# Local blocks: residual states kept staggered by one column between the channel halves

## The edit

The channels 64 to 127 of y and z are stored one column further right than the channels 0 to 63, so that a shifted tile is one slice of all 128 partitions. GpSimd copies this slice to xs in one instruction, between its two operations on q; VectorE's copies are gone. The MLP's mean and centring read z itself, with no zs. What writes a state, namely the layer norm ahead of the blocks, the sum with the attention's projection (line 1604) and the sum with the MLP (line 1642), is now two instructions of 64 partitions; the last layer's MLP writes y unstaggered. The column ahead of each batch is zeroed for the upper half at the start. Left out below are declarations.

```diff
@@ -20,7 +20,7 @@
 BATCHES, N = 2, 1024
 TILES_PER_BATCH = N // P
 TILES = BATCHES * TILES_PER_BATCH
-STATE = BATCHES * (N + 1)
+STATE = BATCHES * (N + 1) + 1
 DEPTH = 6
@@ -97,7 +97,7 @@
     return (n // 2) * (N + 1) + 1 + (n % 2) * GROUP
-def layer_norm(nc, tag, res, src, dst, scale, shift, groups, width, eps, update=None):
+def layer_norm(nc, tag, res, src, dst, scale, shift, groups, width, eps, update=None, staggered=False):
@@ -191,8 +191,14 @@
                     dve.wait_ge(done, n - 1)
                 dve.tensor_tensor(normed[n % 2][:], centred[n % 2][:], ps_spread[n % 2][:, 0:width], ALU.mult).then_inc(normed_ready, 1)
                 dve.wait_ge(normed_ready, n + 1)
-                dve.tensor_scalar(dst[:, at:at + width], normed[n % 2][:], scale[:, batch:batch + 1], shift[:, batch:batch + 1],
-                                  ALU.mult, ALU.add).then_inc(done, 1)
+                if staggered:
+                    dve.tensor_scalar(dst[0:64, at:at + width], normed[n % 2][0:64], scale[0:64, batch:batch + 1], shift[0:64, batch:batch + 1],
+                                      ALU.mult, ALU.add)
+                    dve.tensor_scalar(dst[64:P, at + 1:at + 1 + width], normed[n % 2][64:P], scale[64:P, batch:batch + 1], shift[64:P, batch:batch + 1],
+                                      ALU.mult, ALU.add).then_inc(done, 1)
+                else:
+                    dve.tensor_scalar(dst[:, at:at + width], normed[n % 2][:], scale[:, batch:batch + 1], shift[:, batch:batch + 1],
+                                      ALU.mult, ALU.add).then_inc(done, 1)
 STATE_GROUPS = [(group_column(n), n // 2) for n in range(GROUPS)]
@@ -987,7 +993,6 @@
         probsT = sb("probsT", [P, 2, HEADS_B, P])
         outT = sb("outT", [P, PAIRS, P])
-        zs = [sb(f"zs{i}", [P, GROUP]) for i in range(2)]
         centred = sb("centred", [P, GROUP])
         square_z = sb("square_z", [P, GROUP])
         sd = sb("sd", [P, GROUP // P])
@@ -1184,6 +1188,14 @@
             pool.memset(v[1][:], 0.0).then_inc(zeroed, 1)
             pool.memset(probsT[:], 0.0).then_inc(zeroed, 1)
             pool.wait_ge(zeroed, 4)
+            for b in range(BATCHES):
+                pool.memset(y[64:P, column(b * T8):column(b * T8) + 1], 0.0).then_inc(zeroed, 1)
+            pool.wait_ge(zeroed, 6)
+
+            def tokens_of(t, par):
+
+                pool.tensor_copy(xs[par][:], y[:, ds(column(t), P)]).then_inc(xs_ready, 1)
+
             def tables(l):
                 pool.wait_ge(scales_in, 16 * 6 * (l + 1))
@@ -1212,7 +1224,15 @@
                                        ALU.mult).then_inc(ready, 1)
                 if 0 in lags:
+
+                    if 1 in lags:
+                        pool.wait_ge(v_half, 2 * T)
+                    if not isinstance(s, int):
+                        pool.wait_ge(y_ready, GROUPS * l + 2 * b)
+                    elif 2 in lags:
+                        pool.wait_ge(y_ready, GROUPS * l + 2 * b - 2)
                     add(rot_q, turned_q, parts_q_ready, sum_q_ready)
+                    tokens_of((b * T8 + s + 1) % TILES, 1 - par)
                     unit(rot_q, turned_q, sum_q_ready, unit_q_ready, qT_half, 0)
                 if 1 in lags:
@@ -1223,6 +1243,7 @@
                     add(rot_k, turned_k, parts_k_ready, sum_k_ready)
                     unit(rot_k, turned_k, sum_k_ready, unit_k_ready, kT_half, HEADS_B)
+            tokens_of(0, 0)
             tables(0)
             stream(pool, step, middle)
@@ -1323,11 +1344,11 @@
         @block.tensor
         def _(pe):
             pe.wait_ge(zeroed, 4)
-            def mean(l, b, n):
-
-                G = l * GROUPS + 2 * b + n
-                pe.wait_ge(zs_half, 2 * G + 2)
-                pe.matmul(ps_norm[n], mean_mat[:], zs[n][:], start=True, stop=True).then_inc(mean_ready, 1)
+            def mean(l, b, n, ended):
+
+                at = group_column(2 * b + n)
+                pe.wait_ge(z_ready, ended)
+                pe.matmul(ps_norm[n], mean_mat[:], z[:, at:at + GROUP], start=True, stop=True).then_inc(mean_ready, 1)
             def variance(l, b, n):
@@ -1377,7 +1398,7 @@
                         pe.wait_ge(y_ready, GROUPS * l + 2 * b - 1)
                     turn(rot_q, unit_q_ready, None, qT_half)
                 if 0 in lags:
-                    pe.wait_ge(xs_half, 2 * T + 2)
+                    pe.wait_ge(xs_ready, T + 1)
                     project(psQ, q_ready, parts_q_ready, square_q_ready, 0)
                     if 2 in lags:
                         pe.wait_ge(y_ready, GROUPS * l + 2 * b - (2 if isinstance(s, int) else 0))
@@ -1425,7 +1446,7 @@
                     pe.wait_ge(w_mlp_in, 16 * 13 * (ahead[0] + 1))
                     if 1 in lags:
                         pe.wait_ge(shifted_ready, T)
-                    mean(ahead[0], ahead[1], 0)
+                    mean(ahead[0], ahead[1], 0, ahead[2] - T8 // 2)
                 if 0 in lags:
                     for half in range(2):
                         if 2 in lags:
@@ -1470,7 +1491,7 @@
                             pe.wait_ge(gelu_ready, 3 * (G - 1) + c + 1)
                         pe.matmul(ps_gate[c][0:size, :], w_1[:, MLP + lo:MLP + lo + size], xn[:, n, :], start=True, stop=True).then_inc(gate_ready, 1)
                     if n == 0:
-                        mean(l, b, 1)
+                        mean(l, b, 1, ended)
                     for c, (lo, size) in enumerate(CHUNKS):
                         if c == 2 and n == 0:
                             variance(l, b, 1)
@@ -1491,26 +1512,13 @@
         @block.vector
         def _(dve):
             dve.wait_ge(zeroed, 4)
-            def shift_tile(t, par):
-
-                at = column(t)
-                dve.tensor_copy(xs[par][0:64, :], y[0:64, ds(at, P)]).then_inc(xs_half, 1)
-                dve.tensor_copy(xs[par][64:P, :], y[64:P, ds(at - 1, P)]).then_inc(xs_half, 1)
-
-            def shifted(l, b, n, ended):
-
-                at = group_column(2 * b + n)
-                dve.wait_ge(z_ready, ended)
-                dve.tensor_copy(zs[n][0:64, :], z[0:64, at:at + GROUP]).then_inc(zs_half, 1)
-                dve.tensor_copy(zs[n][64:P, :], z[64:P, at - 1:at - 1 + GROUP]).then_inc(zs_half, 1)
-
             def centre(l, b, n):
                 G = l * GROUPS + 2 * b + n
+                at = group_column(2 * b + n)
                 dve.wait_ge(mean_ready, G + 1)
-                dve.wait_ge(zs_half, 2 * G + 2)
                 dve.wait_ge(scaled_ready, G)
                 dve.wait_ge(square_z_ready, G)
-                dve.tensor_tensor(centred[:], zs[n][:], ps_norm[n], ALU.subtract).then_inc(centred_ready, 1)
+                dve.tensor_tensor(centred[:], z[:, at:at + GROUP], ps_norm[n], ALU.subtract).then_inc(centred_ready, 1)
             def invert(l, b, n):
                 G = l * GROUPS + 2 * b + n
@@ -1545,9 +1553,6 @@
                 if isinstance(s, int) and s == 0 and b == 0 and 0 in lags:
                     dve.wait_ge(rope_ready, 4 * (l + 1))
-                if ahead:
-
-                    shifted(ahead[0], ahead[1], 0, ahead[2] - T8 // 2)
                 if 0 in lags:
                     dve.wait_ge(norm_ready, T)
@@ -1588,26 +1593,17 @@
                     dve.reciprocal(inv_sum[:], row_sum[:]).then_inc(inv_sum_ready, 1)
                 if 0 in lags:
                     rotary_sin(psK, turned_k, parts_k_ready, 2)
-                if 0 in lags:
-
-                    if 1 in lags:
-                        dve.wait_ge(v_half, 2 * T)
-                    if not isinstance(s, int):
-                        dve.wait_ge(y_ready, GROUPS * l + 2 * b)
-                    elif 2 in lags:
-                        dve.wait_ge(y_ready, GROUPS * l + 2 * b - 2)
-                    shift_tile((b * T8 + s + 1) % TILES, 1 - par)
                 def add_projection():
                     dve.wait_ge(wo_ready, T - 1)
                     at = column(tile_at(b, s, 2))
-                    dve.tensor_tensor(z[:, ds(at, P)], y[:, ds(at, P)], psS[:, 0:P], ALU.add).then_inc(z_ready, 1)
+                    dve.tensor_tensor(z[0:64, ds(at, P)], y[0:64, ds(at, P)], psS[0:64, 0:P], ALU.add)
+                    dve.tensor_tensor(z[64:P, ds(at + 1, P)], y[64:P, ds(at + 1, P)], psS[64:P, 0:P], ALU.add).then_inc(z_ready, 1)
                 if ahead:
                     add_projection()
                     invert(ahead[0], ahead[1], 0)
-                    shifted(ahead[0], ahead[1], 1, ahead[2])
                 if 1 in lags:
                     dve.wait_ge(probs_ready, T)
@@ -1639,10 +1635,12 @@
                         scale(l, b, 1)
                     dve.wait_ge(mlp_ready, G + 1)
                     at = group_column(2 * b + n)
-                    dve.scalar_tensor_tensor(out=y[:, at:at + GROUP], in0=ps_y[n], scalar=vecs[:, 2:3], in1=z[:, at:at + GROUP],
+                    to = at if isinstance(l, int) and l == LAST else at + 1
```

(9 more changed lines are left out.)

## The program it belongs to

```python
DEPTH, HEADS, DIM_HEAD, WINDOW, DIM_INNER = 6, 16, 64, 32, 341

def shift_tokens(t):
    a, s = jnp.split(t, 2, -1)
    s = jnp.pad(s, ((0, 0), (1, 0), (0, 0)))[:, :-1]
    return jnp.concatenate([a, s], -1)

def attn_layer(x, Wqkv, qs, ksc, Wo):
    q, k, v = jnp.split(x @ Wqkv, 3, -1)       # then 16 heads of 64
    q, k = l2norm(q) * qs, l2norm(k) * ksc
    ...                                        # rotary on q and k, attention over own and previous window of 32
    return out @ Wo

def ffn_layer(x, g, bln, W1, b1, W2, b2):
    mu = x.mean(-1, keepdims=True)
    var = ((x - mu) ** 2).mean(-1, keepdims=True)
    xn = (x - mu) / jnp.sqrt(var + 1e-05) * g + bln
    a, gate = jnp.split(xn @ W1 + b1, 2, -1)
    return a * gelu(gate) @ W2 + b2

for i in range(DEPTH):
    x = attn_layer(shift_tokens(x), ...) + x
    x = ffn_layer(shift_tokens(x), ...) + x
```

## The kernel as it stood

| What | Value |
|---|---|
| median of 3 runs | 3904.56 us (3898.9 to 3905.77) |
| span of the profiled execution | 3896.6 us |
| busy over the span | PE 3299.6, VectorE (DVE) 3022.0, ScalarE (ACT) 2012.2, GpSimd (POOL) 1097.2 us |
| stretch of the local blocks, 1230 to 3430 us | DVE busy 1987.25 us, PE 1764.47, ACT 1340.92, POOL 1019.95; granted clock 0.97 |
| six steady steps, 1870 to 1990 us | DVE busy 117.91 of 120 us, PE 93.52, ACT 74.44, POOL 62.21; granted clock 1.00 |
| starts of the xs copies (line 1497) of two successive steps | 2049.07 and 2068.79 us |
| copies of xs on DVE, all | line 1497: 97; line 1498: 97, 219.1 us busy |
| PE's wait for xs in a steady step | 1.65 us, ahead of the projection at 2052.48 us |
| GpSimd's gap between its sum and its product on q, a steady step | 0.56 us, to 2064.20 us |
| DVE's wait for the square of q behind the MLP | 2.98 us, to 2017.24 us |

### One profiled run, no edit

The page is one execution under the profiler, slowest core; times in us unless marked ns, Lnnn a source line. Parts: engine busy times, 40 slices in busy tenths (PEclk is TensorE's granted clock), DMA queues, the critical chain, the costliest instruction groups (busy, mean ns, idle before and its releaser), DMA issues. The chain is left out here.

```text
span 3896.6 us, 71287 instructions
## 1 busy us (share of the span) xinstructions
PE 3299.6 (85%) x25164; PEld 1850.2 (47%) x25164; DVE 3022.0 (78%) x3833; ACT 2012.2 (52%) x2780; POOL 1097.2 (28%) x610
## 2 busy tenths in 40 slices
PE   5999999999965788878787878887878787878997
PEld 2222222222234555555555555555555555547886
DVE  3777777777734989898989898989898988955664
ACT  1455555555532656665666565656556565631111
POOL 2000000000012545354535453544353444410000
PEclk6999999999976999999999999999999999988998
DMA  3000000000021100110010001000100110010000
GB/s 108 12 15 16 14 14 15 15 15 14 15 92 38 41 22 28 30 42 23 28 45 27 22 27 45 27 21 23 50 27 17 33 28 22 22 33 1 0 0 28
DMA packets 70709, 107.04 MB, mean 27 GB/s; under 512 B 26790, under 2 KB 41012, under 8 KB 69684
## 3 DMA queue, kind: packets, MB, share of 16 engines
q1 hardware_dynamic: 69716, 104.37, 9.3%
q10 hardware_dynamic: 864, 0.79, 0.1%
HBM read 38.79 MB, written 15.73 MB: 14 GB/s over the span
## 5 line engine op out<-in xcount | busy, mean ns | idle before, releaser
L918 DVE TENSOR_REDUCE a_part_max<-a_ps_max 128x1 f32<-128x512 f32 x1024 | 683.1, 690 | 290.5 <-PE a_ps_max L840 288.6
L816 ACT ACTIVATE a_expT<-a_ps_scoresT 128x1024 f32<-128x1024 f32 x512 | 516.8, 1024 | 315.6 <-PE a_ps_scoresT L852 310.0
L861 PE MATMUL a_ps_out<-a_expT,a_v_op 128*32 128x512 f32 x2048 | 537.6, 605 | 0.6 <-issue 0.5
L1204 POOL TENSOR_TENSOR b_turned_q<-b_rot_q,b_turned_q 128x1024 f32<-128x1024 f32 x96 | 226.8, 2363 | 925.8 <-DVE b_turned_q L1540 925.8
L1618 DVE STREAM_TRANSPOSE b_probsT<-b_probs 32x1024 f32<-32x1024 f32 x384 | 474.6, 1236 | 14.1 <-POOL b_probs L1220 2.0
L840 PE MATMUL a_ps_max<-a_k_op,a_q_op 96*128 96x512 bf16 x1024 | 401.5, 392 | 25.0 <-DMA a_k_op<-terms_k 21.1
L840 PEld LDWEIGHTS a_ps_max<-a_k_op,a_q_op 96*128 96x128 bf16 x1024 | 98.3, 96 | 515.5 <-DVE a_part_max L918 428.5
L1420 PE MATMUL b_psD<-b_probsT,b_v 128*64 128x128 f32 x3072 | 337.9, 278 | 5.8 <-DVE b_probsT L1618 5.8
L1421 PE MATMUL b_psD<-b_probsT,b_v_back 128*64 128x128 f32 x3072 | 332.9, 274 | 0.0
L1435 PE MATMUL b_psD<-b_w_qkv,b_xs 128*128 (+1 forms) x384 | 215.1, 648 | 116.7 <-ACT b_outT L1284 116.7
L1370 PE MATMUL b_psQ<-b_w_qkv,b_xs 128*128 (+1 forms) x384 | 194.2, 629 | 138.6 <-DVE b_xs L1498 138.6
(11 more groups left out here) (292 smaller groups left out, 6259.2 us busy)
## 6 DMA issues: line engine op xcount, KB each, us to landing
b_v_back<-b_v SPq DMA_DIRECT2D x96, 384.0 KB, 3.5
b_v_back<-b_v SPq DMA_DIRECT2D x96, 128.0 KB, 3.4
b_w_qkv<-L_ffn_Wqkv SPq DMA_DIRECT2D x6, 1536.0 KB
sums<-a_outT SPq DMA_DIRECT2D x512, 16.0 KB
j_got<-sums SPq DMA_DIRECT2D x16, 512.0 KB
a_q_op<-terms_q SPq DMA_DIRECT2D x64, 48.0 KB
a_k_op<-terms_k SPq DMA_DIRECT2D x64, 48.0 KB
b_w_o<-L_ffn_Wo SPq DMA_DIRECT2D x6, 512.0 KB
```

What stands on the lines that cost most here:

```text
L816: act.activation(expT[kt % RING][:], ps_scoresT[kt % 2][:], ACT.Exp, scale=SCALE_A).then_inc(exp_ready, 1)
L861: last_mm = pe.matmul(ps_out[lo:lo + 32, :], v_op[(u // 2) % 2][:, kt, :], expT[kt % RING][:, 512 * half:512 * half + 512], start=(kt < 2) ...
L918: dve.tensor_reduce(part_max[:, qt, half:half + 1], ps_max[half][:], AX.X, ALU.max).then_inc(max_taken, 1)
L1204: pool.tensor_tensor(turned[:], rot[:], turned[:], ALU.add).then_inc(added, 1)
```

## Timing with the edit

Change in run time: -5.6%.

The changed kernel takes 3686.57 us (median of 4 runs, 3680.18 to 3688.85) against 3903.55 us before, the median of 4 runs (the three of the table and one more): 217 us less, a ratio of 0.9443 with a 95% interval of 0.943 to 0.9456. The profiled execution has a span of 3683.0 us, against 3896.6 before.

A forecast was written before the change was run, and what follows sets the result against it. VectorE was taken to set the pace in the local blocks. 200 us from 96 steps plus 15 from the MLP's copies, less 20 for doubled y sums and PE's loop, gave about 195 us: 3710 us, range 3680 to 3752.

The forecast's parts named there:

- the split of the sums: Sum z in each step: its second instruction adds about 0.2 us, as one of 289 ns overlaps its neighbour.
- the MLP's copies: VectorE's zs copies for the MLP, 25.3 us for the lower half, lie partly on the path: 15 us more gain.
- the stretch taken as six steady steps: Local blocks: VectorE busy for 117.91 of 120 us over six steady steps of 19.71 us.
- VectorE's plain copies waited for GpSimd: Two xs copies ahead of the transposes: 3.3 us a step, read as waiting for GpSimd, not moving columns.
- A part of the removed time became a wait: Ahead of the transposes: some 0.9 of 3.3 us becomes a wait for GpSimd's product; transposes start 2.4 us earlier.
- The net gain of a steady step: Each attention step in the local blocks: 2.1 us less; 96 steps give 200 us.
- GpSimd's copy: GpSimd's own xs copy: about 0.3 us, fits the gap of about 0.56 us ahead of its next product, costs nothing.
- TensorE's loop: Output projection through scores and VectorE's shift: about 17.3 us, close under VectorE's 17.6 us step; may eat a few tenths.
- The doubled sums y: Sums with the MLP, 24 times 0.75 us, mostly fall into waits behind the MLP.
- The strongest way to slower: GpSimd's copy of y takes 3 us and more, delaying q and turns; step 19.8 us, about 3915 us; slower: chance 0.02.

## Afterwards

### Why the prediction was right, and which steps were off

The forecast was 3710 us (3680 to 3752), faster; measured were 3686.57 us against 3903.55. The direction and the mechanism held. That the total came within 24 us of the forecast is partly luck: the split of the sums cost 46 us where 19 were forecast, and the MLP's copies were worth 65 us where 15 were. Two readings were off without bearing on the sum: the step is 19.72 us and not 19.71, and the stretch taken as six steady steps ends with copies for the MLP.

**The main cause: VectorE's plain copies waited for GpSimd.** The prediction read the 3.3 us that two copies of 64 x 128 elements took in each step as waiting for GpSimd's running operations. It is shown by the kernel before with nothing changed but the form of these copies, a reduction over an axis of length one at the same place on the same engine: they took 0.27 and 0.28 us in place of 1.04 and 2.28 us, the steady step fell from 19.72 to 17.43 us, and the kernel from 3904.6 us, measured beside it, to 3703.8 us. That is 201 us without any change of layout or engine, of the 217 that the change gave. With only these copies moved to GpSimd, the layout as it was, the kernel took 3705.3 us. The MLP's larger plain copies say the same: 0.42 us each for 64 x 512 elements where GpSimd had nothing to do, 2.01 us for one beside its operations. The section "Who interferes with whom" of the page "SBUF — State Buffer" of the Trainium skill says that a VectorE copy can take a pair of SBUF ports that it shares with GpSimd, as an exclusive lock held for a whole instruction, while a tensor_reduce never does. The traces agree, with 2.28 us for the copy and 0.28 for the reduction.

**A part of the removed time became a wait: right.** The prediction said that 0.9 us of the 3.3 would turn into a wait for GpSimd's product on the probabilities, and the transposes start 2.4 us earlier. In the changed kernel VectorE waits 1.01 us there and the transposes start 2.29 us earlier (2.19 us behind the last rotary product's start, not 4.48). So it was the second copy that the step paid for: with one copy of all 128 partitions put back on VectorE in the changed kernel, it took 1.05 us, ended within 0.07 us of that product, and the kernel took 3689.5 us, as the change does.

**The second instruction of the sum z, forecast at 0.2 us a step: mis-sized.** This is the first step of the sum that failed. The instruction was priced by its own overlap with its neighbour, and it also delayed the two behind it: it cost 0.54 us, the changed kernel's step of 17.97 us against 17.43 with only the copies moved. The net gain of a steady step was so 1.75 us and not 2.1. Most of the excess was the order of the halves: with the upper half first the step fell to 17.73 us and the kernel to 3658.4 us. With the lower half first, the upper sum, the norm and the product behind it each start only when the instruction before has ended. The upper sum starts at partition 64 and the norm at 0 again; the product reads PSUM from partition 0, where the last to read PSUM was the upper sum, from 64. With the lower half last the norm starts inside the sum again (0.21 us behind the start of a sum of 0.28), and the product inside the norm. The section "Two Vector instructions with no wait between them" of "VectorE: DVE Perf Modes" in the Trainium skill has this as a model: an instruction whose input or output starts in another group of 32 partitions than the last access to the same memory did, SBUF or PSUM, is held until all earlier VectorE instructions have finished. The distances of 0.32 us against 0.21, and 1.25 against 1.13, agree. That the start partition is the reason is a reading by this model; what the run shows is that the order alone makes the difference.

**GpSimd's copy, forecast at 0.3 us and free: right.** It takes 0.29 us and ends before GpSimd's next product starts.

**TensorE's loop, forecast at 17.3 us and perhaps to eat a few tenths of a step of 17.6 us: nothing of it shows.** The 17.3 us were given without their working. At 17.43 us VectorE still waited for GpSimd's product alone in the steady step (0.51 us), and at 17.73 us for the same.

**The MLP's copies, forecast at 15 us: the largest miss.** The prediction took them by their mean duration in the kernel before and as partly hidden. Put back in the changed kernel they cost 65 us (3751.4 against 3686.6). Two things were left out. First, a pair of them stands ahead of the transposes beside GpSimd, where the upper one took 2.0 us in nine of twelve half layers; the transposes started 3.0 us later for it, and the step ahead of the MLP was 0.9 us longer by the other pair. A mean duration from the kernel before could not give this, as the price rose once the xs copies were gone: from VectorE's reciprocal of the deviation to the first transpose, which holds the pair, passed 2.9 us before and 4.0 us with only the xs copies moved. Second, with the copies TensorE waits longer in eleven of the half layers, 2.1 to 2.3 us against 1.2 ahead of the MLP's first mean and 4.1 to 5.2 us against 1.7 ahead of its first matmuls, and its granted clock fell. In nine of eleven half layers it was low already in the projection of v ahead of the MLP (2.61 to 3.54 us for what takes 1.88 in the changed kernel; granted clock 0.60 at one place, against 1.00), and the MLP's first four matmuls took 3.44 to 3.75 us in all twelve, against 1.95 to 1.96 us in six of twelve in the changed kernel. Over eleven half layers the traces of the two differ by 69.3 us: 42.2 for the copies themselves and 28.2 in the two stretches where the clock was low (14.0 from the step's first norm to that reciprocal, 14.2 from the MLP's first scaling to its second centring), less 1.1 us elsewhere. In the two half layers where the clock stayed up ahead of the MLP, the first of these stretches took 14.0 and 14.1 us, as in the changed kernel (14.0 to 14.3), and 15.6 to 15.9 us in the other nine.

**How the parts add up.** From the kernel before: 199 us less by moving the xs copies, 46 more by the staggered layout with its split sums, 65 less by dropping the zs copies, together 218.

**The doubled sums y, forecast to fall into waits: right.** From the start of the last sum to the next norm passed 3.72 us before and 3.74 after, and the stretch from the MLP's second centring to that norm, which holds all of them, took 207.8 us over eleven half layers in both kernels.

**The strongest way to slower did not come about,** since GpSimd's copy took 0.29 us and not 3.

Left open is why TensorE's clock fell in some half layers and not in others, so the 28 us can come out otherwise in a kernel with the same waits. Between the kernel before and the changed one, the time from the MLP's first scaling to its second centring fell from 88.3 to 74.8 us over the 12 half layers. At one place where the kernel before had 3.77 us of idle time and then a granted clock of 0.73, the changed one had 1.69 us and 1.00.

### What to carry to other kernels

A small VectorE copy that takes microseconds beside a running GpSimd operation is waiting, and the cure can be as small as another form of instruction: in the kernel before, all these copies written as reductions over an axis of length one gave 3682.3 us in the old layout, what the whole relayout gave (3686.6). It pays only beside a running operation: with GpSimd idle, a plain copy of 64 x 512 elements took 0.42 us and the reduction 0.68. Count a removed wait only to the next thing that the engine must wait for: of 3.3 us of copies 2.3 were to be had, and one of the two copies was free. Where an operation is split by partitions, put last the part that starts where the following instructions start: that order alone was worth 28 us here (3658.4 against 3686.6).

### What the runs showed of the hardware that was not expected

- A plain copy slips in between two GpSimd operations that follow each other without a gap: a single copy of 128 x 128 elements, put back on VectorE in the changed kernel, ended 0.07 us behind GpSimd's product, while the following sum took its usual 2.36 us.
- TensorE's granted clock fell in the MLP in some half layers and not in others, behind the same wait. With all copies as reductions, TensorE sat idle for 2.92 us ahead of the MLP's first matmuls in two half layers; four matmuls then took 3.75 us at a granted clock of 0.58 over the stretch in one, which is mostly the lower level of 1.2 GHz, and 1.96 us at 1.00, the 2.4 GHz level, in the other. The shorter idle time was expected to keep the clock up, and it did not always. With the MLP's copies gone and 1.69 us of idle time, the changed kernel had 1.00 in one half layer and 0.54 in the next. It can also fall behind a shorter wait ahead of the MLP's first mean: with the MLP's copies in the changed kernel TensorE was idle for 2.1 to 2.3 us there and the clock fell in nine of eleven half layers, in the kernel before with 2.1 to 2.3 us in one of eleven, and in the changed kernel with 1.2 us in none. What decides it is not settled by these runs. The section "Part 1: The HAM clock gate" of the page "TensorE: Matmul & The Clock Gate" of the Trainium skill says that idle time brings the engine back to half rate; the wait of 2.92 us followed by 0.58 agrees, and the one followed by 1.00 shows that here the wait alone did not decide.
